# Order of copies, feed-forward work and projections in a fused attention stage

**Trace summary.** How to read it: one execution, slowest core, us unless ns; L and a number is a source line. 1 busy time by engine, 2 the same in 40 slices (tenths; PEclk the granted TensorE clock), 3 DMA queues, 4 the chain that set the end, 5 groups by cost and what they waited for, 6 DMA issues and landing times.

```text
span 2181.2 us, 42154 instructions
## 1 busy us (share of the span) xinstructions
PE 1882.2 (86%) x13185; PEld 1123.1 (51%) x13185; DVE 1296.0 (59%) x3135; ACT 1066.4 (49%) x2212; POOL 279.3 (13%) x283
## 2 busy tenths in 40 slices
PE   6888631999998899999999999999999899999954
PEld 3555421222222256666766666756666666666643
DVE  5767795223333355555566676557667656676756
ACT  2333111766776455565455555345555535555511
POOL 3444432000000000000200000020000020000120
PEclk8999855988998899999999999999999999999987
DMA  3000089788787001011000100101001000100100
GB/s 105 1 0 0 20 122 156 89 94 92 87 97 80 17 15 28 14 27 28 15 15 15 27 14 14 25 15 28 14 14 27 15 24 15 28 13 13 28 20 10
DMA packets 78107, 79.66 MB, mean 37 GB/s; under 512 B 4901, under 2 KB 58662, under 8 KB 77847
## 3 DMA queue, kind: packets, MB, share of 16 engines
q1 hardware_dynamic: 77975, 78.08, 22.9%
HBM read 70.06 MB, written 7.60 MB: 36 GB/s over the span
## 4 chain that ended last, share of the span: by engine, by line
PE 64%; issue 13%; DVE 8%; DMA 7%; ACT 4%; POOL 2%; SPq 1%; DVEq 1%; ACTq 0%; POOLq 0%; PEldq 0%
PE banks L1362 14%; PE banks L1400 13%; PE banks L1378 11%; PE banks L1319 5%; DMA arena<-wT_dram 4%; PE banks L1239 3%; PE banks L1230 3%; PE banks L1322 3%; PE banks L1514 2%; ACT arena L965 2%; DMA parts_dram<-arena 1%; ACT arena L926 1%; PE banks L1262 1%; DVE arena L553 1%; PE banks L1484 1%
## 5 line engine op out<-in xcount | busy, mean ns | idle before, releaser
L1772 DVE CUSTOM_DVE_ANT_0 arena<-banks,mod_rows 128x640 f32<-128x640 f32 (+7 forms) x512 | 369.5, 755 | 209.5 <-PE banks L1362 166.5
L965 ACT ACTIVATE arena<-arena 128x640 f32<-128x640 f32 (+7 forms) x512 | 392.8, 770 | 91.1 <-DVE arena L1772 88.3
L1362 PE MATMUL banks<-arena 64*128 64x512 f32 (+3 forms) x1536 | 344.0, 519 | 41.5 <-DVE arena L553 24.3
L1400 PE MATMUL banks<-const,arena 128*128 128x128 f32 x2304 | 363.7, 285 | 2.0 <-DVE arena L533 0.8
L531 ACT ACTIVATE arena<-banks 128x512 f32<-128x512 f32 (+3 forms) x384 | 174.6, 489 | 367.8 <-PE banks L1400 365.6
L1400 PEld LDWEIGHTS banks<-const,arena 128*128 128x128 f32 x2304 | 246.0, 141 | 158.9 <-issue 141.8
L1378 PE MATMUL banks<-arena 128*64 128x128 f32 x4608 | 308.1, 278 | 2.6 <-DVE arena L533 2.0
L926 ACT ACTIVATE arena<-banks 128x1024 f32<-128x1024 f32 x256 | 247.0, 1023 | 87.4 <-PE banks L1230 85.3
L533 DVE COPY arena<-banks 128x512 f32<-128x512 f32 (+3 forms) x384 | 202.0, 554 | 115.0 <-PE banks L1400 112.1
L1378 PEld LDWEIGHTS banks<-arena 128*64 128x64 f32 x4608 | 246.6, 136 | 44.5 <-issue 41.9
L1362 PEld LDWEIGHTS banks<-arena 64*128 64x128 f32 x1536 | 153.0, 187 | 179.1 <-issue 131.2
(11 more groups left out here) (189 smaller groups left out, 2006.4 us busy)
## 6 DMA issues: line engine op xcount, KB each, us to landing
arena<-wT_dram SPq DMA_DIRECT2D x64, 512.0 KB, 22.5
mod_rows<-inv_dram SPq DMA_DIRECT2D x64, 256.0 KB, 4.1
arena<-in_qkv SPq DMA_DIRECT2D x34, 192.0 KB, 3.9
arena<-parts_dram SPq DMA_DIRECT2D x48, 128.0 KB, 5.6
parts_dram<-arena SPq DMA_DIRECT2D x8, 384.0 KB, 8.5
x<-in_x SPq DMA_DIRECT2D x4, 512.0 KB, 9.1
wT_dram<-arena SPq DMA_DIRECT2D x8, 256.0 KB, 4.7
arena<-in_r_const SPq DMA_DIRECT2D x1, 1536.0 KB, 6.6
```

What stands on the lines that cost most here:

```text
L965: act.activation(row, row, ACT.Exp, bias=neg_max[:, u:u + 1], scale=-1.0, accum_out=denom[:, parity, u:u + 1]).then_inc(a["exp"], 1)
L1362: last = pe.matmul(bank(2 * hh + at // GW)[:, 0:w], q_pair[head, parity, i * P:(i + 1) * P], k_pair[head, parity, at:at + w], start=True, ...
L1400: last = pe.transpose(bank(turn_bank(i, hh, q))[:, kk % GT * P:(kk % GT + 1) * P], probs[:, 2 * (i % 2) + hh, kk * P:(kk + 1) * P], ident)
L1772: dve.tensor_tensor_reduce(out=probs[:, 2 * (step % 2) + hh, 0:w], in0=banks[:, 2 * hh:2 * hh + 2, :].rearrange("p n t -> p (n t)")[:, 0:w ...
```

**Starting point.**

| | before |
|---|---|
| time, median of 3 (range) | 2172.62 us (2169.3 to 2179.96) |
| the profiled execution: time, span | 2183.07 us, 2181.2 us |
| PE (TensorE matmul) busy | 1882.2 us, 86% |
| DVE (VectorE) busy | 1296.0 us, 59% |
| ACT (ScalarE) busy | 1066.4 us, 49% |
| POOL (GpSimd) busy | 279.3 us, 13% |
| in 1420 to 1660 us of the span: PE, DVE, ACT busy | 224.49, 162.32, 129.89 of 240 us |
| TensorE clock granted in that stretch | 0.98 of full |
| PE L1362 (scores): busy, idle before | 344.0 us, 41.5 us, of that 24.3 ended by DVE L553 |

**Task.**

```python
att = jnp.einsum('bhcq,bhCq->bhcC', q, k) / d_query
att = jnp.where(causal, att, -jnp.inf)
p = jax.nn.softmax(att, axis=-1)
y = jnp.einsum('bhcC,bhCv->bhcv', p, v)
z = jnp.einsum('dvh,bhcv->bcd', W, y) * (math.sqrt(d_embed / d_value) / num_heads)
...
gate = fp4_linear(x, w_gate)        # fp4_linear quantises both operands, then x @ w.T
y = fp4_linear(x, w_up)
h = jax.nn.silu(gate) * y
return fp4_linear(h, w_down)
```

**Modification.** On VectorE the feed-forward work of steps 2 to 7 stands ahead of the copies of that step (turned tile, projections) and no longer behind them; only the update of x stays behind. On ScalarE the copy of the turned hidden tile stands in step 7 behind the copy of the turned probabilities and ahead of the exponentials, no longer behind these. The sixth projection moves from step 3 to step 2, and the transpose of the inverses and its copy from step 2 to step 3, on TensorE right behind that step's scores.

```diff
-        AHEAD = {0: (0, 1), 1: (2, 3), 2: (4,), 3: (5,)}
+        AHEAD = {0: (0, 1), 1: (2, 3), 2: (4, 5)}
...
@@ ScalarE, pair
                             take_turned(act, n - 1, TB - 1, 0, True)
+                        if tile is not None and not first and step == 7:
+                            take_hidden_tile(TB * (b - 1) + tile)
                         for hh in range(2):
...
-                        if prev and step == 2:
+                        if prev and step == 3:
                             take_inverses(n - 1, AHEAD_BANKS[1])
...
-                            if step == 7:
-                                take_hidden_tile(m)
...
@@ TensorE, project_next
-                    if m == 5:
-                        pe.wait_ge(a["inv_sb"], ONE + n - 1)
                     project(n, turn, parity, m, AHEAD_BANKS[m % 2])
...
@@ TensorE, scores_of
                         if i == GT and hh == 0:
                             if next_turn is not None:
                                 pe.wait_ge(a["v_sb"], ONE + 2 * n + 4)
-                            else:
+                            if prev:
                                 pe.wait_ge(a["inv_sb"], ONE + n)
...
@@ TensorE, pair
                         scores_of(n, parity, step, prev, next_turn)
+                        if prev and step == 3:
+                            if next_turn is not None:
+                                pe.wait_ge(a["v_sb"], ONE + 2 * n + 4)
+                            turn_inverses(n - 1, AHEAD_BANKS[1])
                         if step == 0 and prev:
...
-                        if prev and step == 2:
-                            if next_turn is not None:
-                                pe.wait_ge(a["k_sb"], ONE + 2 * n + 4)
-                            turn_inverses(n - 1, AHEAD_BANKS[1])
...
@@ VectorE, pair
                         for hh in range(2):
                             masked_max(n, step, hh, prev)
-                        if step:
-                            take_turned(dve, n, step - 1, 1, prev)
-                        elif prev:
-                            take_turned(dve, n - 1, TB - 1, 1, True)
-                            invert(n - 1, 1 - parity)
-                        if next_turn is not None:
-                            for m in AHEAD.get(step, ()):
-                                if m not in TAKEN_BY_SCALAR:
-                                    if m == 5 and prev:
-                                        dve.wait_ge(a["pv"], ONE + TB * n)
-                                    take_projection(dve, n + 1, 1 - parity, m, AHEAD_BANKS[m % 2])
-                        elif next_b is not None and step in (GT - 1, GT):
-                            norm_group(dve, 2, a, next_b, step - GT + 1)
                         if tile is not None and not first:
                             m = TB * (b - 1) + tile
                             if step == 2:
                                 gate_tile(m)
...
                             if step == 7:
                                 quantise_rows_tile(TB * (b - 1) + p, p)
+                        if step:
+                            take_turned(dve, n, step - 1, 1, prev)
+                        elif prev:
+                            take_turned(dve, n - 1, TB - 1, 1, True)
+                            invert(n - 1, 1 - parity)
+                        if next_turn is not None:
+                            for m in AHEAD.get(step, ()):
+                                if m not in TAKEN_BY_SCALAR:
+                                    if m == 5 and prev:
+                                        dve.wait_ge(a["pv"], ONE + TB * n)
+                                    take_projection(dve, n + 1, 1 - parity, m, AHEAD_BANKS[m % 2])
+                        elif next_b is not None and step in (GT - 1, GT):
+                            norm_group(dve, 2, a, next_b, step - GT + 1)
                         if tile is not None and not first and step == 7:
                             update_tile(m, tile)
```

**Predicted.** TensorE sets the pace in the attention stage, VectorE and ScalarE at short hand-overs, and only those can move. Terms -15 +10 -3 +5 = -3 us, with a lean to more: 2168 us, range 2148 to 2187.

**Outcome.** New time over old: 1.0204, so slower.

| | before | after |
|---|---|---|
| time, median (range) | 2171.69 us (2169.3 to 2179.96) | 2217.28 us (2212.41 to 2222.61) |
| ratio to before | | 1.0204, 95% interval 1.0166 to 1.0241 |
| span of the profiled execution | 2181.2 us | 2220.8 us |
| PE, DVE, ACT busy | 1882.2, 1296.0, 1066.4 us | 1860.2, 1315.7, 1058.6 us |

A forecast was written before the change was run, and what follows sets the result against it.

The forecast's parts named there:

- earlier maxima and later copies nearly cancel: Steps 4 to 6 of a pair with a row tile: VectorE's two shifts nearly offset, 0.1 us saved in each of 21 pairs.
- The strongest way to slower: VectorE's late copies hold TensorE in steps 4 to 6 too, 0.8 us in each of 21 pairs: 2188 us.
- The end of a pair: Down product's 1.13 us wait for ScalarE's hidden copy goes, later copies delay the next transposes: about 0.6 us gain remains.
- The middle of a pair: Sixth projection to step 2, inverses to step 3: +0.4 us in 24 pairs; first pair of a batch -0.87, last +1.2.

**Why the prediction was wrong.**

The forecast was 2168 us, range 2148 to 2187; measured were 2217.28 us, 45.6 us over the kernel before.

**The main cause** is that the change puts VectorE's feed-forward operations of steps 4 and 5 ahead of the copies of turned tiles that TensorE's next transposes wait for, just where GpSimd scales y by the inverse denominators. While GpSimd runs, these operations wait for it: in the 21 pairs with a feed-forward tile the three roundings take 3.30 us on average instead of 1.58, and TensorE's six transposes of step 6 wait 48.1 us. Behind this wait the clock granted to TensorE fell from 2.4 to 1.2 GHz for a while in 8 of the 21 pairs, which cost about 12 us more; before the change it never did so there. With only these three operations put behind the copies again, the kernel took 2165.3 us. With all of the change and GpSimd's scaling delayed to where VectorE has no such operation ahead of a copy, it took 2171.35 us; with the scaling cut to one column, 2164.15 us, against 2156.26 us for the kernel before cut in the same way. With the projection and the inverses alone moved back, the scaling starts a step earlier and falls on the operations of step 4 instead, again ahead of a copy, and the kernel still took 2202.97 us. Before the change the scaling fell beside a copy out of PSUM, which it doesn't slow, and for the most part on one operation behind it, where VectorE lost 0.69 us a pair.

**The step that failed** is the sentence that in steps 4 to 6 earlier maxima and later copies nearly cancel, worth 0.1 us saved per pair. Measured from the scores of step 4 to those of step 7, a pair took 13.34 us before and 14.70 after by medians, and about 1.5 us more in the 8 pairs in which the clock fell: +1.4 us or more instead of -0.1. The forecast gave no working for its 0.1 and nothing in it allows for GpSimd. The trace of the kernel before had the sign: L472, an operation of the quantisation, takes 1.29 us under GpSimd's two operations, against 0.52 elsewhere, and the question was not asked what the reordering would put under them. Without the collision the estimate was nearly right: from step 4 to step 7 a pair takes 12.79 us with the scaling delayed, and 12.58 in the kernel before with the scaling cut to one column, so that the order alone costs 0.2 us there.

**The strongest way to slower** was named: VectorE's late copies holding TensorE in steps 4 to 6, at 0.8 us a pair and 2188 us in all. That late copies would hold TensorE was right. What made them so late, GpSimd, was not in the forecast, and the wait was 2.3 us (48.1 / 21); the order alone gives 0.6 us (12.1 / 21, with the scaling cut to one column).

**The end of a pair** was forecast to give 0.6 us of the 1.13 that TensorE's down product waited for ScalarE's copy of the hidden tile. That wait went as forecast, and the transposes waited for the late copies as forecast, but 1.20 us and not 0.5: medians give 0.18 us saved. Over 21 pairs this is some 9 us less gain. In one pair's timeline the row quantisation ended at 1512.25 and the copies began at 1512.57, a hand-over of 0.3 us that was left out, and the transposes began 0.83 us after that, where the reckoning had about 0.6.

**The middle of a pair**, with the sixth projection a step earlier and the inverses a step later, was forecast at +0.4 us, with -0.87 us in the first pair of a batch and +1.2 us in the last. This part was right. Batch 0, in which nothing else changes, shows +0.32 us in an inner pair (35.33 to 35.65), -0.85 in the first and +1.09 in the last, 2.2 us in all. In a pair with a feed-forward tile steps 2 to 4 took 8.30 us against 8.28. It was the smaller matter: with the projection and the inverses moved back the kernel still took 2202.97 us.

**What the rest of the change gives.** With VectorE's order put back and the rest kept, the kernel took 2174.57 us. ScalarE's earlier copy frees the down product, but the up product then waits 24.8 us for the gating, which stands behind two copies in step 2. The parts belong together; the one that spoils them is the quantisation in steps 4 and 5. With only its three roundings put back, the kernel took 0.9981 of the time before (interval 0.9961 to 1.0001): no clear gain.

What stays open: with the scaling cut to one column in both kernels 8 us remain between them. Batch 0 has 2.2 of them and the last pairs of batches 1 and 2 have 1.7 and 1.6; the rest was not followed. Why the clock fell behind the wait in 8 pairs and not in the 13 others is not shown either.

**What to carry to other kernels.**

Before operations are moved ahead of a hand-over, look which engine runs beside the place where they land: here the same rounding took 0.52 us in one place and up to 1.6 us in another. Where one row of a group is two or three times as long as the others of its shape, find out what runs at that time, and keep such operations behind the copy that others wait for, or move the other engine's work. One wait on an engine that is 13% busy gave back all that the reordering had cost. And price a new wait on TensorE by the whole interval around it, as its clock can fall behind the wait and the work that follows then takes longer too.

**What the runs showed of the hardware.**

A GpSimd multiplication of two 128x512 float32 operands in SBUF delays VectorE operations on SBUF by up to about its own length. Two-input ones of 128x352 took up to 1.62 us in the changed kernel instead of 0.52 (one of the two GpSimd operations takes 1.27 us by itself), and the one-input mask L474 took 1182 ns on average instead of 344 where the scaling fell on it. A copy from PSUM to SBUF (0.69 us) and the masked maximum from PSUM (0.82 us of 640 columns) ran inside GpSimd's time at their usual lengths. GpSimd is delayed too: its two operations together took 2.50 us alone and 2.77 to 3.16 us among the roundings in 20 of 21 pairs. Where operations on SBUF stand under all of GpSimd's time, VectorE loses 1.72 us a pair on the roundings and 1.71 us on the masking. In the kernel before, where the maximum and the copy from PSUM stand under a part of it, it loses 0.69 us. What that costs the kernel also depends on who waits behind it: 15 us before, 53 us after the change.

After waits of up to 2.5 us in step 6 the clock granted to TensorE fell from 2.4 to 1.2 GHz in 8 of 21 pairs of the changed kernel, and the same work between the scores of steps 6 and 7 took 6.4 to 6.6 us of busy time instead of 4.9 (seven pairs; 7.3 instead of 5.7 in the last pair of a batch). With the roundings put back, or with the scaling cut to one column, it fell in none.

The Trainium skill, page "SBUF — State Buffer", section "SBUF: two separate sides", says that VectorE and GpSimd share a pair of ports as an exclusive lock, taken by GpSimd operations and by VectorE operations with two SBUF inputs or in a two-port mode, and that "the other fully blocks". By that rule the trace agrees for the roundings: 1.56 and 1.47 us are an operation of 0.52 us behind about 1 us of waiting each. That the one-input mask is blocked as well fits the rule's second case. No run names the mode of an operation, but the rows fit two ports: from 128x128 to 128x352 the masks (L474) go from 0.23 to 0.34 us and the two-input roundings from 0.29 to 0.52, an estimated 0.5 and 1.0 ns a column.
